# Batch norm of a dense tail, bank by bank, with three steps on GpSimd and dummy matmuls moved

### Which function is being tuned?

```python
x = jnp.concatenate([u, cur, lau, hmean], axis=-1)          # 512 x 448
x = _bn(x, bn0_g, bn0_b)
x = leaky_relu(_bn(x @ mlp_w1 + mlp_b1, bn1_g, bn1_b), 0.1) # 512 x 512
x = leaky_relu(_bn(x @ mlp_w2 + mlp_b2, bn2_g, bn2_b), 0.1) # 512 x 256
return x @ mlp_w3 + mlp_b3                                  # 512 x 2

def _bn(x, g, b):
    return (x - mean(x, axis=0)) * rsqrt(var(x, axis=0) + EPS) * g + b
```

### Which lines change?

The batch norm of layers one and two runs one bank at a time instead of two. With the mean m of a bank without its bias c, gain g, offset b and root s, the offset of the bank was made on VectorE as g c / s - (g (m + c) / s - b). Now GpSimd makes m + c, c - (m + c) and g (c - (m + c)), and VectorE makes one step g (c - (m + c)) / s + b. The statistics of the pooled columns are taken in two parts: 496 columns while the pipeline drains, and the last 16 at its end. On TensorE two early matmuls of layer one go from after the last pooling to before it, and the counts of dummy matmuls change: 5 to 3 before the last pooling, 6 to 0 after it, 7 to 0 after layer one, 8 to 9 after layer two, 8 and 3 to 2 and 4 around layer three. The leaky step of the first block of layer two moves behind the gains of the second.

```diff
+            for k in range(6):                       # on GpSimd, after the gathers
+                affine, bias, own = (bn1, mb1, k) if k < 4 else (bn2, mb2, k - 4)
+                col, own = slice(4 + k, 5 + k), slice(own, own + 1)
+                pool.wait_ge(var_ready, 3 + k)
+                pool.tensor_tensor(bn_mean[:, col], bn_mv[:, 4 + k:5 + k, 0], bias[:, own], ALU.add)\
+                    .then_inc(over_steps, 1)
+                pool.wait_ge(over_steps, 3 * k + 1)
+                pool.tensor_tensor(bn_over[:, col], bias[:, own], bn_mean[:, col], ALU.subtract)\
+                    .then_inc(over_steps, 1)
+                pool.wait_ge(over_steps, 3 * k + 2)
+                pool.tensor_tensor(bn_gm[:, col], affine[:, 0, own], bn_over[:, col], ALU.mult)\
+                    .then_inc(over_steps, 1)
...
                 if isinstance(t.q, int) and t.q == quarters + 3:
                     mlp1(pe, 0, (1,))
-                    mlp1(pe, 1, (0,))
+                    mlp1(pe, 1, (0, 1))
                     pe.wait_ge(hist_taken, quarters)
-                    hold(pe, ps_hist, 5)
+                    hold(pe, ps_hist, 3)
...
                 if isinstance(t.q, int) and t.q == quarters + LAG - 1:
-                    mlp1(pe, 1, (1,))
                     mlp1(pe, 2, (0, 1))
                     mlp1(pe, 3, (0, 1))
-                    hold(pe, ps_hist, 6)
...
             for m in range(1, 4):
                 mlp1(pe, m, range(2, 4)).then_inc(mlp1_done, 1)
-            hold(pe, ps_hist, 7)
...
             mlp2(3, 1).then_inc(mlp2_done, 1)
-            hold(pe, ps_z1[0][0], 8)
+            hold(pe, ps_z1[0][0], 9)
...
-                hold(pe, ps_z1[0][0], (8, 3)[k])
+                hold(pe, ps_z1[0][0], (2, 4)[k])
...
-            for half in range(2):
-                ms = (2 * half, 2 * half + 1)
-                std(act, 4 + ms[0], 2, 3 + half)
-                scaled(1 + half, 4 + ms[0], [y1[:, m, :] for m in ms], [ps_z1[half][m % 2] for m in ms])
+            for m in range(4):
+                std(act, 4 + m, 1, 3 + m)
+                scaled(m, y1[:, m, :], ps_z1[m // 2][m % 2])
...
         # gains, on VectorE
-            if bias is not None:
-                chain(dve.tensor_tensor(bn_mean[:, cols], mean, bias[:, these], ALU.add))
-                mean = bn_mean[:, cols]
-                chain(dve.tensor_tensor(bn_gb[:, cols], gamma, bias[:, these], ALU.mult), True)
-            chain(dve.tensor_tensor(bn_gm[:, cols], gamma, mean, ALU.mult), True)
+            if bias is None:
+                chain(dve.tensor_tensor(bn_gm[:, cols], gamma, mean, ALU.mult), True)
             dve.wait_ge(std_ready, MOMENTS.index(first) + 1)
             chain(dve.reciprocal(bn_inv[:, cols], bn_std[:, cols]))
+            last = dve.tensor_tensor(bn_scale[:, cols], gamma, bn_inv[:, cols], ALU.mult)
+            chain(last, True)
+            if bias is not None:
+                dve.wait_ge(over_steps, 3 * (first - 3))
             for k in range(count):
                 col = slice(first + k, first + k + 1)
-                chain(dve.scalar_tensor_tensor(out=bn_shift[:, col], in0=bn_gm[:, col], scalar=bn_inv[:, col],
-                                               in1=affine[:, 1, own + k:own + k + 1],
-                                               op0=ALU.mult, op1=ALU.subtract), True)
-            chain(dve.tensor_tensor(bn_scale[:, cols], gamma, bn_inv[:, cols], ALU.mult))
-            if bias is not None:
-                for k in range(count):
-                    col = slice(first + k, first + k + 1)
-                    last = dve.scalar_tensor_tensor(out=bn_off[:, col], in0=bn_gb[:, col], scalar=bn_inv[:, col],
-                                                    in1=bn_shift[:, col], op0=ALU.mult, op1=ALU.subtract)
-                last.then_inc(scale_ready, 1)
+                last = dve.scalar_tensor_tensor(out=bn_off[:, col], in0=bn_gm[:, col], scalar=bn_inv[:, col],
+                                                in1=affine[:, 1, own + k:own + k + 1],
+                                                op0=ALU.mult, op1=ALU.subtract if bias is None else ALU.add)
+                if bias is None:
+                    chain(last, k < count - 1)
+                else:
+                    last.then_inc(scale_ready, 1)
...
+        def pooled_moments(dve, chain, part):
+            turns = (slice(0, S - 1), slice(S - 1, S))[part]
+            for k in range(2):
+                columns = pooled_t[:, k, :].rearrange("p (r s) -> p r s", s=S)[:, :, turns]
+                chain(dve.bn_stats(bn_pooled[:, k, 6 * part:6 * part + 6], columns), k == 0 or part == 0)
...
+                if plan.halves == 1 and t.q == 4 * units + 2:
+                    dve.wait_ge(pooled_taken, units - 1)
+                    pooled_moments(dve, own_chain, 0)
...
-            moments(dve, chain, 2, [pooled_t[:, 0, :], pooled_t[:, 1, :]])
+            for k in range(2):
+                last = dve.bn_aggr(bn_mv[:, 2 + k, :], bn_pooled[:, k, :])
...
-            moments(dve, chain, 4, ps_y1[0:2], mlp1_done, 0)
-            gains(dve, chain, 4, 2, bn1, 0, mb1)
-            moments(dve, chain, 6, ps_y1[2:4], mlp1_done, 2)
-            dve.wait_ge(normed, 1)
-            leaky(x1[:, 0, :], y1[:, 0, :]).then_inc(x1_ready, 1)
-            gains(dve, chain, 6, 2, bn1, 2, mb1)
-            for m in range(1, 4):
-                dve.wait_ge(normed, m + 1)
-                leaky(x1[:, m, :], y1[:, m, :]).then_inc(x1_ready, 1)
+            for m in range(4):
+                moments(dve, chain, 4 + m, [ps_y1[m]], mlp1_done, m)
+                if m > 0:
+                    dve.wait_ge(normed, m)
+                    leaky(x1[:, m - 1, :], y1[:, m - 1, :]).then_inc(x1_ready, 1)
+                gains(dve, chain, 4 + m, 1, bn1, m, mb1)
+            dve.wait_ge(normed, 4)
+            leaky(x1[:, 3, :], y1[:, 3, :]).then_inc(x1_ready, 1)
             moments(dve, chain, 8, [ps_z2[:, :]], mlp2_done, 0)
             gains(dve, chain, 8, 1, bn2, 0, mb2)
             moments(dve, chain, 9, [ps_hist[:, :]], mlp2_done, 1)
-            dve.wait_ge(normed, 5)
-            leaky(x2[:, 0, :], y2[:, 0, :]).then_inc(x2_ready, 1)
             gains(dve, chain, 9, 1, bn2, 1, mb2)
-            dve.wait_ge(normed, 6)
-            leaky(x2[:, 1, :], y2[:, 1, :]).then_inc(x2_ready, 1)
+            for m in range(2):
+                dve.wait_ge(normed, 5 + m)
+                leaky(x2[:, m, :], y2[:, m, :]).then_inc(x2_ready, 1)
```

More of the change, by code:

```diff
@@ L257, in rec_kernel @@
         bn_raw = sb("bn_raw", [P, 10, 6])
+        bn_pooled = sb("bn_pooled", [P, 2, 12])
         bn_mv = sb("bn_mv", [P, 10, 2])
@@ L261, in rec_kernel @@
         bn_gm = sb("bn_gm", [P, 10])
-        bn_gb = sb("bn_gb", [P, 10])
+        bn_over = sb("bn_over", [P, 10])
         bn_inv = sb("bn_inv", [P, 10])
@@ L266, in rec_kernel @@
         bn_scale = sb("bn_scale", [P, 10])
-        bn_shift = sb("bn_shift", [P, 10])
         half_out, result, result_rest = [spent_w[:, k * 4 * NOUT:(k + 1) * 4 * NOUT].rearrange(
@@ L373, in rec_kernel @@
         mlp3_done = sem("mlp3_done")
+        over_steps = sem("over_steps")
         scale_ready = sem("scale_ready")
@@ L1052, in _, with scaled @@
                 scalar_loop(act, SORTED)
[L1054 to L1058, removed]
+            def scaled(k, y, bank):
+                act.wait_ge(scale_ready, k + 1)
+                act.activation(y, bank[:, :], ACT.Identity, scale=bn_scale[:, 4 + k:5 + k],
+                               bias=bn_off[:, 4 + k:5 + k]).then_inc(normed, 1)
             std(act, 2, 2, 2)
-            for half in range(2):
-                ms = (2 * half, 2 * half + 1)
-                std(act, 4 + ms[0], 2, 3 + half)
-                scaled(1 + half, 4 + ms[0], [y1[:, m, :] for m in ms], [ps_z1[half][m % 2] for m in ms])
+            for m in range(4):
+                std(act, 4 + m, 1, 3 + m)
+                scaled(m, y1[:, m, :], ps_z1[m // 2][m % 2])
             for m in range(2):
-                std(act, 8 + m, 1, 5 + m)
-                scaled(3 + m, 8 + m, [y2[:, m, :]], [(ps_z2, ps_hist)[m]])
+                std(act, 8 + m, 1, 7 + m)
+                scaled(4 + m, y2[:, m, :], (ps_z2, ps_hist)[m])
         def moments(dve, chain, first, sources, done=None, turn=0):
@@ L1098, in gains @@
-            chain(dve.tensor_tensor(bn_scale[:, cols], gamma, bn_inv[:, cols], ALU.mult))
-            if bias is not None:
-                for k in range(count):
-                    col = slice(first + k, first + k + 1)
-                    last = dve.scalar_tensor_tensor(out=bn_off[:, col], in0=bn_gb[:, col], scalar=bn_inv[:, col],
-                                                    in1=bn_shift[:, col], op0=ALU.mult, op1=ALU.subtract)
-                last.then_inc(scale_ready, 1)
-        MOMENTS = (0, 2, 4, 6, 8, 9)
+                last = dve.scalar_tensor_tensor(out=bn_off[:, col], in0=bn_gm[:, col], scalar=bn_inv[:, col],
```

(19 more changed lines are left out.)

### What did one profiled run look like?

One profiled execution on the slowest core, in us unless ns is written; L12 is line 12 of the kernel. 1 busy time (PEld: TensorE's weight loads), 2 busy tenths in 40 slices (PEclk: granted clock), 3 DMA queues, 4 the chain that ended last, 5 costly groups with the idle time before them and its releaser, 6 DMA issues.

```text
span 829.5 us, 20564 instructions
## 1 busy us (share of the span) xinstructions
PE 787.8 (95%) x7316; PEld 620.4 (75%) x7316; DVE 630.7 (76%) x2164; ACT 446.3 (54%) x1475; POOL 583.9 (70%) x666
## 2 busy tenths in 40 slices
PE   3479999999999999999999999999999999999998
PEld 2257778787878788788788788888788888777733
DVE  6599999857767877777777877877777877777545
ACT  4236555536545565555655655555555555665612
POOL 6577777777777777777777777777777777777300
PEclk9999999999999999999999999999999999999999
DMA  7333333323553333323333333333523333232100
GB/s 167 46 42 40 39 38 40 39 34 38 36 44 40 41 36 38 37 36 41 39 41 40 40 40 40 40 36 34 38 39 41 40 40 41 39 41 27 17 1 1
DMA packets 44435, 32.90 MB, mean 40 GB/s; under 512 B 16922, under 2 KB 33958, under 8 KB 44326
## 3 DMA queue, kind: packets, MB, share of 16 engines
q0 software_dynamic: 19072, 19.57, 26.9%
q1 hardware_dynamic: 25110, 11.53, 6.0%
q10 hardware_dynamic: 144, 0.41, 0.2%
HBM read 31.33 MB, written 0.14 MB: 38 GB/s over the span
## 4 chain that ended last, share of the span: by engine, by line
PE 71%; POOL 17%; issue 6%; DVE 3%; DMA 2%; ACT 1%; DVEq 0%; POOLq 0%
PE ps_z L651 21%; PE ps_z L699 18%; POOL hist L509 16%; PE ps_hist L712 15%; PE ps_hist L679 6%; PE ps_soft L663 4%; PE ps_pool L690 3%; DMA hist<-in_L_rec_mat_table,idx_ring 2%; PE ps_z L610 2%; PE ps_pool L706 0%; DVE key L1152 0%; PE ps_z L627 0%; PE ps_z L845 0%; ACT mask_term L1017 0%; PE ps_hist L777 0%
## 5 line engine op out<-in xcount | busy, mean ns | idle before, releaser
L509 POOL DMA_INDIRECT hist<-in_L_rec_mat_table,idx_ring x416 | 399.5, 960 | 133.7 <-issue 126.5
L923 ACT ACTIVATE t<-ps_z,z_bias 128x102 f32<-128x102 f32 (+12 forms) x1024 | 258.3, 364 | 194.4 <-PE ps_z L651 194.4
L651 PE MATMUL ps_z<-hist_t,w_row 128*128 128x102 f32 (+12 forms) x2048 | 250.6, 275 | 1.2 <-DVE w_row L1255 1.0
L651 PEld LDWEIGHTS ps_z<-hist_t,w_row 128*128 128x128 f32 x2048 | 238.8, 192 | 2.3 <-issue 2.1
L1226 DVE TENSOR_SCALAR one_hot<-cat_rows,cat_id 125x256 bf16<-125x256 f16 (+1 forms) x1024 | 214.1, 298 | 4.2 <-DMA cat_rows<-cat_slots 4.2
L1255 DVE SCALAR_TENSOR_TENSOR w_row<-w_raw,cur_t,ps_z 128x256 f32<-128x256 f32 x512 | 210.9, 473 | 0.0
L699 PE MATMUL ps_z<-t,w_sb 128*128 128x403 f32 (+3 forms) x512 | 204.8, 523 | 0.0
L712 PEld LDWEIGHTS ps_hist<-cat_part,one_hot 125*128 125x128 bf16 x1984 | 168.3, 99 | 47.3 <-issue 41.1
L509 POOL DMA_INDIRECT hist<-in_L_rec_cat_table,idx_ring x168 | 164.2, 977 | 51.2 <-issue 51.2
L712 PE MATMUL ps_hist<-cat_part,one_hot 125*128 125x192 bf16 x1984 | 185.2, 246 | 5.5 <-ACT hist_t L934 3.1
L1198 DVE TENSOR_REDUCE hist<-ps_hist 128x128 f32<-128x384 f32 (+1 forms) x128 | 69.7, 544 | 114.6 <-PE ps_hist L712 114.2
(11 more groups left out here) (174 smaller groups left out, 365.7 us busy)
## 6 DMA issues: line engine op xcount, KB each, us to landing
cat_rows<-cat_slots SPq DMA_DIRECT2D x31, 250.0 KB
hist<-in_L_rec_mat_table,idx_ring POOLq DMA_INDIRECT x416, 3.5
hist<-in_L_rec_cat_table,idx_ring POOLq DMA_INDIRECT x168, 3.6
mw<-in_L_rec_mlp_w SPq DMA_DIRECT2D x1, 768.0 KB
w_raw<-in_L_rec_lau_w SPq DMA_DIRECT2D x1, 512.0 KB, 5.6
mw<-in_L_rec_mlp_w SPq DMA_DIRECT2D x1, 512.0 KB
tok_raw<-in_r_mask ACTq DMA_DIRECT2D x1, 400.0 KB, 3.2
tok_raw<-in_r_historical_mid SPq DMA_DIRECT2D x1, 400.0 KB, 4.5
```

The source lines that it names most:

```text
L509: pool.indirect_dma_start(dst, None, table[:, :], bass.IndirectOffsetOnAxis(idx, axis=0)).then_inc(done, 16)
L651: last = pe.matmul(ps_z1[0][m][:, at:at + width], w_row[:, z.two, g, m * P:(m + 1) * P], hist_t[:, z.pair, g, first:first + width], start= ...
L923: last = act.activation(t1[:, z.two, m, at:at + width], ps_z1[0][m][:, at:at + width], ACT.Tanh, scale=0.5, bias=z1_bias[:, m, bass.ds(z.r ...
```

### How fast was the old version?

| | before |
|---|---|
| time, median of 3 runs | 829.58 us (829.49 to 830.45) |
| the profiled execution, its own time | 831.28 us |
| its span | 829.5 us |
| TensorE busy | 787.8 us (95%) |
| VectorE busy | 630.7 us (76%) |
| ScalarE busy | 446.3 us (54%) |
| GpSimd busy | 583.9 us (70%), nothing after 780 us |
| granted TensorE clock after 780 us | 1.00 |

### What happened to the run time?

The changed kernel takes 827.40 us (median of 8 runs, 825.26 to 828.44) against 830.09 us before (8 runs, 829.49 to 832.23). The medians differ by 2.7 us.

A forecast was written before the change was run, and what follows sets the result against it. In the last 35 us TensorE and VectorE's normalization were taken to set the end in turns. Gains of 1.8 us (TensorE's queue) and 1.6 us (layer two), less 0.1 us, make 3.3 us; forecast 826.3 us, range 825.0 to 828.4.

The forecast's parts named there:

- TensorE's queue: Ahead of layer one's final sixteen matmuls: dropping six dummies and moving two matmul instructions saves 2.1 us, of which 1.8 counted.
- an earlier start of layer two: With x1 coming bank by bank, layer two ends about 15.2 instead of 16.8 us after the final sixteen start: -1.6 us.
- Behind layer two: After layer two: one chain step less, but the first block's leaky step queues behind the second's gains; about +0.1 us.
- hidden beside the root: GpSimd's three chained steps per bank take about 0.13 us each, 0.1 to 0.17 between, hidden while the root is made.
- The rival: Narrow GpSimd tensor_tensor costs nearly 0.71 us; every bank's gains wait 1 to 1.7 us, 8 in all; kernel about 834 us.

### Why was the prediction right, and which step failed?

The change has two gains of about 2 us each and one loss of 2 us. Counted from an event ahead of everything that was changed, the next to last copy into `pooled_t`, the output store is issued 4.39 us earlier (35.58 us behind that copy instead of 39.97). Of these, 1.99 us are lost again, because the end then waits for GpSimd's drain, the instruction with which an engine finishes its own work before all engines meet at the end. From the copy to the end it is 39.40 us instead of 41.80: 2.40 us less in the traces, 2.7 us in the medians (827.40 against 830.09 us). The prediction was 826.3 us, with 825.0 to 828.4 as its range: 1.8 us from TensorE's queue, 1.6 us from an earlier start of layer two, 0.1 us lost behind it, 3.3 us in all, and no term for the drain. That the time lay in the range is in part luck: what was predicted up to the store was 1.1 us too small, and that made up for a good half of the missing 2.0 us.

- **TensorE's queue ahead of the final sixteen matmuls of layer one: right.** It was priced at 1.8 us, from six dropped dummies and two matmul instructions moved, less 0.45 us where they went. It measured 1.95 us. Where they went the cost was 0.28 us (the last copy into `pooled_t` came 9.49 us behind the next to last instead of 9.21). With TensorE's lines changed alone, the time from the next to last copy to these matmuls was the same as in the changed kernel, 13.51 us instead of 15.46, and nothing behind them became shorter. The pooled statistics were taken in one part there; so taking them in two, which the prediction counted on to have x0 (layer one's normalized input) ready ahead of TensorE, was not needed for it.
- **An earlier start of layer two: right, a little small.** It was priced at 1.6 us and measured 1.99 us. The blocks of x1, layer one's normalized outputs, were forecast 5.7, 8.0, 10.3 and 12.5 us behind the start of those matmuls, and came 5.5, 7.7, 10.0 and 12.1 us behind it: VectorE's cycle per bank was 2.21 us instead of 2.3. The last block is hardly earlier than before (12.2 us), as was said; the work left behind it is smaller. Layer two was to end 15.2 instead of 16.8 us behind that start, and ended 14.96 instead of 16.96 us behind it. One reading was off: behind the second block of x1 the kernel before ran seven matmuls without a pause, not eight, as one had run by then.
- **Neither of the two stands well alone.** With TensorE's part alone the kernel took 829.00 us (ratio 0.9984), with the norm part alone 830.38 us (ratio 1.0008), against 830.67 us for the kernel before. The norm alone is held by the old dummies, above all by the eight between the halves of layer three: they ran partly at half the clock and took 2.74 us, and the second half, whose input was ready at their start, came behind them.
- **Behind layer two: 0.1 us more was forecast, and 0.45 us less came.** The forecast set one step less in the chain against a leaky step queued later. The second block of layer two's output was ready 0.78 us earlier, 5.39 us behind layer two's first statistics instead of 6.17. The second half of layer three, which needs it, started 0.49 us earlier, 5.85 us behind them instead of 6.34, since TensorE had the first half and two dummies to finish. These are its matmuls, before and after:

```profile
824.75 0.95 PE L858 MATMUL ps_soft<-mw,t 128*128 128x2 f32 x8
```

```profile
816.71 0.95 PE L870 MATMUL ps_soft<-mw,t 128*128 128x2 f32 x8
```

- **The step that failed: GpSimd's three steps per bank were to cost nothing, "hidden beside the root".** That holds only where VectorE takes their result. Nothing was asked about what GpSimd does behind its last one. Its drain ends 8.75 us behind its last instruction, and with the last step at 814.46 it ended at 823.21, 2.0 us behind the finished store. One such step put at the very end of the kernel before made that kernel end 7.4 us later, counted from the same copy (836.63 against 830.67 us, one run). With a few more dummies, so that TensorE's clock stays up to the store, the time from the copy to the end was 39.40 us with the last steps on GpSimd and 37.51 us with the steps of layer two back on VectorE; these kernels took 827.36 and 825.77 us.
- **The rival, that a GpSimd step on one column costs nearly the 0.71 us of one on 256, fell.** A step on one column took 0.19 us instead of the assumed 0.13, and 0.51 us in three of the eighteen cases (below). VectorE's offset step never waited for more than a few hundredths of a microsecond.

What stays open: why the drain takes 8.75 us. And where TensorE's clock falls near the end is known from one profile of each kernel. That more dummies move it, and that this is worth 0.93 us with layer two's steps on VectorE (37.51 instead of 38.44 us), is told by two profiles alone; the times do not show it, since the ratios to the kernel before are 0.9957 (0.9938 to 0.9976) with nine dummies and 0.9954 (0.9936 to 0.9972) with more.

### What carries over to other kernels?

Work moved to an engine that had already finished is not free just because it hides in the middle of the chain: ask when that engine would now be done, drain included, and compare it with the end of the output store. Dummy matmuls are best read one by one, as some keep the clock and others stand in front of work that is ready; here six in front of ready work cost 1.46 us, and six more in idle gaps of another place gave 0.9 us in the one pair of profiles that shows it. And when two profiles differ by more than the medians do, cut both at an event ahead of the change before explaining anything.

### What did the runs show of the hardware?

GpSimd's closing drain ended 8.74 to 8.76 us behind its last instruction in all eight profiles, whether that was a gather (two profiles) or a 128x1 step of 0.19 to 0.20 us (six).

In the changed kernel GpSimd's steps on one column took 0.19 to 0.20 us each, and 0.51 us in three of eighteen cases, those issued while VectorE's leaky step ran. The timeline of the second bank:

```profile
802.39 0.71 DVE L1440 SCALAR_TENSOR_TENSOR t<-hist 128x512 f32<-128x512 f32 x1
802.63 0.51 POOL L614 TENSOR_TENSOR bn_over<-mb,bn_mean 128x1 f32<-128x1 f32 x1
```

The GpSimd step ends at 803.14, 0.04 us behind the leaky step; in the two other cases too it began inside a leaky step and ended 0.05 us behind it, while the steps that began 0.02 us ahead of one took 0.19 us. The Trainium skill, "GPSIMD Engine Reference", section Specifications, says that GpSimd shares its interfaces to SBUF with VectorE and contends with instructions there that have two SBUF inputs; the leaky step is one, and the trace agrees.

TensorE's granted clock fell to half (0.50) ahead of the output store in four kernels: the changed one (behind layer three, where it cost at most a few hundredths of a microsecond), that with layer two's steps back on VectorE, that with TensorE's part alone, and that with the norm part alone. In the last three it fell around the second half of layer three, whose eight matmuls then took 1.42, 1.60 and 1.71 us instead of 0.95. TensorE had stood idle for about 1 us in front of one half of layer three there (0.99, 1.02 and 1.11 us), and for 0.89 us in the changed kernel. In the kernel before, whose dummies left 0.29 us in front of the first half, the clock stayed up to the end. Idle time alone does not tell: with TensorE's part alone the engine had also stood idle for 1.80 us ahead of layer two, and the clock stayed at 1.00 through that stage. No rule for the fall follows from these profiles.
